# A three-pass graph network: three message blocks per node group, z kept transposed, and float32 edge products in pass one

**Profile.** The page is one execution under the profiler, slowest core; times in us unless marked ns, Lnnn a source line. Parts: engine busy times, 40 slices in busy tenths (PEclk is TensorE's granted clock), DMA queues, the critical chain, the costliest instruction groups (busy, mean ns, idle before and its releaser), DMA issues. The chain is left out here.

```text
span 1745.5 us, 45395 instructions
## 1 busy us (share of the span) xinstructions
PE 1610.5 (92%) x11379; PEld 1454.5 (83%) x11406; DVE 1180.2 (68%) x3980; ACT 1030.9 (59%) x2556; POOL 894.8 (51%) x1295
## 2 busy tenths in 40 slices
PE   2799999999959898998589999999999999999997
PEld 1699999999947676766389999999999999999986
DVE  3788888888727687878546666666666666666665
ACT  0466666666527676777545666666666666666655
POOL 4587777778368666663074443333333333333211
PEclk9899999999969999999899999999999999999999
DMA  2599999999859999999754444444444444444431
GB/s 74 140 305 296 310 309 309 307 305 312 288 163 279 293 292 292 311 305 291 210 173 126 139 134 141 135 137 135 135 135 135 135 135 135 135 136 138 129 114 61
DMA packets 422667, 350.59 MB, mean 201 GB/s; under 512 B 46544, under 2 KB 350354, under 8 KB 422578
## 3 DMA queue, kind: packets, MB, share of 16 engines
q1 hardware_dynamic: 268738, 206.70, 39.0%
q10 hardware_dynamic: 135024, 104.30, 18.4%
q0 software_dynamic: 18816, 38.57, 8.1%
HBM read 207.83 MB, written 141.56 MB: 200 GB/s over the span
## 5 line engine op out<-in xcount | busy, mean ns | idle before, releaser
L915 POOL TENSOR_TENSOR node_in<-node_in,b2b_bc 128x512 f32<-128x512 f32 x98 | 126.4, 1290 | 468.1 <-PE banks L946 468.0
L370 POOL DMA_INDIRECT erows<-x_tab,src_now x196 | 202.8, 1035 | 74.6 <-issue 45.2
L370 POOL DMA_INDIRECT erows<-in_x_dram,src_now x196 | 206.4, 1053 | 50.7 <-issue 45.2
L503 ACT ACTIVATE std<-mv,eps 128x4 f32<-128x4 f32 x196 | 58.1, 297 | 289.6 <-DVE mv L494 198.9
L370 POOL DMA_INDIRECT erows<-y_tab,src_now x196 | 199.6, 1018 | 47.1 <-issue 45.5
L334 ACT ACTIVATE part<-banks,omu_mean 128x128 f32<-128x128 f32 x392 | 122.5, 363 | 162.1 <-PE banks L304 104.6
L1065 DVE TENSOR_TENSOR aggT_lo<-banks,aggT_hi 128x512 fp32r<-128x512 f32 x98 | 67.8, 692 | 148.8 <-ACT aggT_hi L1025 148.8
L1049 DVE TENSOR_TENSOR edgeT_lo<-banks,edgeT_hi 128x512 fp32r<-128x512 f32 x98 | 67.8, 692 | 139.8 <-ACT edgeT_hi L1008 139.8
L523 ACT ACTIVATE done<-val,nmr,rstd 128x128 f32<-128x128 f32 x392 | 161.0, 491 | 0.0
L346 DVE SCALAR_TENSOR_TENSOR mess<-banks,u_mean,part 128x128 f32<-128x128 f32 x392 | 118.8, 344 | 56.2 <-ACT part L334 55.2
L994 PE MATMUL banks<-w2b,node_hid 128*128 128x128 f32 x784 | 151.4, 275 | 1.0 <-DVE val L1061 1.0
(11 more groups left out here) (185 smaller groups left out, 5004.8 us busy)
## 6 DMA issues: line engine op xcount, KB each, us to landing
window<-messages SPq DMA_DIRECT2D x784, 64.0 KB
window<-messages SPq DMA_DIRECT2D x392, 65.0 KB
node_in<-in_x_dram SPq DMA_DIRECT2D x98, 256.0 KB, 4.2
x_tab<-val ACTq DMA_DIRECT2D x98, 256.0 KB
z_tab<-done ACTq DMA_DIRECT2D x98, 256.0 KB
node_in<-z_tab ACTq DMA_DIRECT2D x98, 256.0 KB
y_tab<-done ACTq DMA_DIRECT2D x98, 256.0 KB
node_in<-y_tab SPq DMA_DIRECT2D x98, 256.0 KB, 2.6
```

The costliest lines, as they stand in the source:

```text
L370: pool.indirect_dma_start(erows[:, g.slot(8), v, :], None, table, IndirectOffsetOnAxis(ap=src_now[:, g.slot(8), v:v + 1], axis=0), bounds_ ...
L915: pool.tensor_tensor(node_in[:, n.slot(8), :, :], node_in[:, n.slot(8), :, :], b2b_bc[:, :].unsqueeze(1).to_broadcast([P, U, D]), ALU.add) ...
```

**Old kernel.**

| | before |
|---|---|
| median of 3 runs | 1751.06 us (1748.01 to 1755.45) |
| profiled execution, its own time | 1747.66 us |
| its span in the profile | 1745.5 us |
| TensorE (PE) busy | 1610.5 us, 92% |
| VectorE (DVE) busy | 1180.2 us, 68% |
| ScalarE (ACT) busy | 1030.9 us, 59% |
| GpSimd (POOL) busy | 894.8 us, 51% |
| DMA | 350.59 MB, mean 201 GB/s |

**Computes.**

```python
def spline_conv(x, src, dst, u, W, root, bias):
    h = jnp.einsum('nd,kdo->kno', x, W)
    msg = (1.0 - u)[:, None] * h[0][src] + u[:, None] * h[1][src]
    agg = segment_sum(msg, dst) / max(count(dst), 1)
    return agg + x @ root + bias

t = spline_conv(x, src, dst, u, W1, root1, b1)
t = spline_conv(t, src, dst, u, W2, root2, b2)
x = layernorm(x + t)
h = relu(concat([x[src], edge_attr]) @ W1a + b1a) @ W1b + b1b
agg = segment_sum(h, dst) / max(count(dst), 1)
h2 = concat([x, agg, u_glob]) @ W2a + b2a
out = layernorm(x + relu(h2) @ W2b + b2b)
```

**Change tried.**

- A group of 512 nodes takes three message blocks of 128 rows, for 176, 168 and 168 nodes, in place of four for 128 nodes each. Passes one and three sum them by products of 176 or 168 columns on high and low parts of the messages (pass three used float32 products with a one-hot weighted by 1/count; the weight now goes into the messages as they are made, with the bias weighted by GpSimd). Pass two keeps float32 and takes two 128-column products for each block, since a block now spans two tiles.
- Pass one keeps x transposed (xT, copied by ScalarE); GpSimd makes its high part, VectorE the low part. z is made transposed by one 512-column product and stored so; pass two transposes it back into the sum in place of adding it by a 512-column product with the identity.
- z is read and y written in pieces of 2 KB in place of 512 bytes; y lies in memory in another order, for which the sources are worked out once (rows_of_y), and the output is written in pieces of 512 bytes in place of 2 KB.
- The edge products of pass one are one float32 instruction each in place of three split passes, and VectorE's low part of the rows falls away. The inverse count leaves the stored message rows (520 bytes become 516).
- The lag of the node stage in pass two is 10 groups in place of 8, and its blocks are loaded one step earlier.

```diff
+WIDTHS = (176, 168, 168)
+OFFSETS = (0, 176, 344)
+W = len(WIDTHS)
+WIDE = max(WIDTHS)
...
-                            mm = split_product(pe, both, [(rowsT_hi[:, g.slot(2), v * P:(v + 1) * P], rowsT_lo[:, g.slot(2), v * P:(v + 1) * P],
-                                                           self.w_hi[:, :, :].rearrange("p k o -> p (k o)"),
-                                                           self.w_lo[:, :, :].rearrange("p k o -> p (k o)"))])
+                        mm = pe.matmul(both, rowsT[:, g.slot(2), v * P:(v + 1) * P],
+                                       self.w[:, :, :].rearrange("p k o -> p (k o)"), start=True, stop=True)
...
-            def low_T(self, dve, g):
...
-                for t in range(U):
-                    at = sp.snap(regs[(n.c % WINDOW_GROUPS) * U + t], min_val=0, max_val=SUMMED + N - P)
-                    sp.dma_start(buffer[:, n.slot(4), t, :], table[bass.ds(at, P), :]).then_inc(s_win[n.slot(4)], 16)
+                    for t in range(W):
+                        at = sp.snap(regs[(n.c % WINDOW_GROUPS) * W + t], min_val=0, max_val=SUMMED - P)
+                        sp.dma_start(buffer[:, n.slot(4), t, :], table[bass.ds(at, P), :]).then_inc(s_win[n.slot(4)], 16)
+        def windows(joined):
+            return (W, OFFSETS, WIDTHS) if joined else (U, [t * P for t in range(U)], [P] * U)
...
-        def make_onehot(dve, n, iota, s_ag, out):
+        def make_onehot(dve, n, iota, s_ag, out, joined):
             if n.follows(2):
                 dve.wait_ge(s_ag, n.back(2).done(1))
-            return dve.tensor_tensor(out[:, n.slot(2), :, :], iota[:, :].unsqueeze(1).to_broadcast([P, U, P]),
-                              rel_all[:, bass.ds(n.number * U, U)].unsqueeze(2).to_broadcast([P, U, P]), ALU.is_equal)
-        def make_weighted_onehot(dve, n, iota, s_oh, s_ag):
-            if n.follows(2):
-                dve.wait_ge(s_ag, n.back(2).done(1))
-            for t in range(U):
-                d = dve.tensor_scalar(onehot[:, n.slot(2), t, :], iota[:, :], rel_all[:, bass.ds(n.number * U + t, 1)],
-                                      inv_all[:, bass.ds(n.number * U + t, 1)], ALU.is_equal, ALU.mult)
-            d.then_inc(s_oh, 1)
-        def spread(b, t):
-            return b[:, :].rearrange("o (u t q) -> o t u q", u=U, t=U)[:, t, :, :]
+            count, width = iota.shape[1], iota.shape[2]
+            rel = rel_all[:, bass.ds(n.number * W, W)] if joined else node_col[:, :].to_broadcast([P, U])
+            return dve.tensor_tensor(out[:, n.slot(2), 0:count * width].rearrange("p (t q) -> p t q", t=count), iota,
+                                     rel.unsqueeze(2).to_broadcast([P, count, width]), ALU.is_equal)
+        def every_window(iota, count):
+            return iota.unsqueeze(1).to_broadcast([P, count, iota.shape[1]])
+        def in_order(t):
+            return t.rearrange("p t (j u) -> p u (t j)", u=U)
...
+        def high_windows(pool, n, buffer, joined):
+            count = windows(joined)[0]
+            return pool.tensor_copy(window_hi[:, n.slot(2), 0:count, :], buffer[:, n.slot(4), 0:count, 0:D])
+        def low_windows(dve, n, buffer, joined):
+            count = windows(joined)[0]
+            return dve.tensor_tensor(window_lo[:, n.slot(2), 0:count, :], buffer[:, n.slot(4), 0:count, 0:D],
+                                     window_hi[:, n.slot(2), 0:count, :], ALU.subtract)
...
-                        pool.wait_ge(s_win[n.slot(4)], n.landed(16 * U, 4))
-                        pool.tensor_tensor(rel_all[:, bass.ds(n.number * U, U)], window1[:, n.slot(4), :, DEST],
-                                           starts[:, bass.ds(n.number * U, U)], ALU.subtract)
-                        pool.tensor_copy(inv_all[:, bass.ds(n.number * U, U)], window1[:, n.slot(4), :, INV])
-                        pool.tensor_copy(window_hi[:, n.slot(2), :, :], window1[:, n.slot(4), :, 0:D]).then_inc(s_dr, 1)
+                        pool.wait_ge(s_xT, n.done(1))
+                        pool.wait_ge(s_win[n.slot(4)], n.landed(16 * windows(edges and nodes)[0], 4))
+                        pool.tensor_tensor(rel_all[:, bass.ds(n.number * W, W)], window1[:, n.slot(4), 0:W, DEST],
+                                           starts[:, bass.ds(n.number * W, W)], ALU.subtract)
+                        high_windows(pool, n, window1, edges and nodes)
+                        pool.tensor_copy(nodeT_hi[:, n.slot(2), :], xT[:, n.slot(4), :]).then_inc(s_hi, 1)
...
-                        pe.wait_ge(s_oh, n1.done(1))
-                        for t in range(U):
-                            pe.matmul(spread(sums, t), window_hi[:, n1.slot(2), t, :], onehot_r[:, n1.slot(2), t, :], start=False, stop=False)
-                            mm = pe.matmul(spread(sums, t), window_lo[:, n1.slot(2), t, :], onehot_r[:, n1.slot(2), t, :],
-                                           start=False, stop=(t == U - 1))
+                        count, offsets, widths = windows(edges and nodes)
+                        columns = sums[:, :].rearrange("o (u q) -> o u q", u=U)
+                        hot = onehot_r[:, n1.slot(2), 0:count * widths[0]].rearrange("p (t u q) -> p t u q", t=count, u=U)
+                        for t in range(count):
+                            at, nq = offsets[t] // U, widths[t] // U
+                            for part in (window_hi, window_lo):
+                                mm = pe.matmul(columns[:, :, at:at + nq], part[:, n1.slot(2), t, :], hot[:, t, :, 0:nq],
+                                               start=False, stop=(t == count - 1 and part is window_lo))
                         mm.then_inc(s_ag, 1)
...
-                        for u in range(U):
-                            mm = pe.matmul(tiles(bank[7])[:, u, :], x1T[:, n2.slot(2), u * P:(u + 1) * P], r2[:, :], start=True, stop=True)
-                        mm.then_inc(s_r2, 1)
+                        pe.matmul(bank[7][:, :], r2[:, :], x1T[:, n2.slot(2), :], start=True, stop=True).then_inc(s_r2, 1)
...
-                            act.wait_ge(s_ag, n.back(2).done(1))
+                        if n.follows(4):
+                            act.wait_ge(s_z, n.back(4).done(1))
                         act.wait_ge(s_T, n.done(1))
-                        act.activation(nodeT_hi[:, n.slot(2), :], bank[3][:, :], ACT.Copy).then_inc(s_hi, 1)
+                        act.activation(xT[:, n.slot(4), :], bank[3][:, :], ACT.Copy).then_inc(s_xT, 1)
...
-                        dve.tensor_tensor(z[:, n3.slot(4), :, :], tiles(bank[7]), node_in[:, n3.slot(8), :, :], ALU.add).then_inc(s_z, 1)
+                        dve.tensor_tensor(in_order(z[:, n3.slot(4), :, :]), tiles(bank[7]),
+                                          xT[:, n3.slot(4), :].rearrange("p (u j) -> p u j", u=U), ALU.add).then_inc(s_z, 1)
                     e.mixed(dve, g.back(2), u_mean if joined else u_all)
-                    e.low_T(dve, g)
                     if n.real():
-                        dve.wait_ge(s_dr, n.done(1))
-                        make_onehot(dve, n, node_iota_u, s_ag, onehot_r)
-                        dve.tensor_tensor(window_lo[:, n.slot(2), :, :], window1[:, n.slot(4), :, 0:D], window_hi[:, n.slot(2), :, :],
-                                          ALU.subtract).then_inc(s_oh, 1)
+                        iota, count = (node_iota_u, W) if joined else (tile_iota_u, U)
                         dve.wait_ge(s_hi, n.done(1))
-                        dve.tensor_tensor(nodeT_lo[:, n.slot(2), :], bank[3][:, :], nodeT_hi[:, n.slot(2), :], ALU.subtract).then_inc(s_lo, 1)
+                        make_onehot(dve, n, every_window(iota[:, :, :].rearrange("p u q -> p (u q)"), count), s_ag, onehot_r, joined)
+                        low_windows(dve, n, window1, joined)
+                        dve.tensor_tensor(nodeT_lo[:, n.slot(2), :], xT[:, n.slot(4), :], nodeT_hi[:, n.slot(2), :], ALU.subtract).then_inc(s_lo, 1)
...
-            LAG = 8
+            LAG = 10
...
+                    load_windows(sp, n.back(-3), messages[1], window, s_win, s_ag, e.s_put if joined else None)
                     e.store(sp, g.back(3))
-                    load_windows(sp, n.back(-2), messages[1], window, s_win, s_ag, e.s_put if joined else None)
...
-                        pe.matmul(sums[:, :], ident[:, :], node_in[:, n.slot(8), :, :].rearrange("p u f -> p (u f)"),
-                                  start=False, stop=False)
-                        for t in range(U):
-                            mm = pe.matmul(tiles(sums)[:, t, :], onehot[:, n.slot(2), t, :], window[:, n.slot(4), t, :],
-                                           start=False, stop=(t == U - 1))
+                        for u in range(U):
+                            pe.matmul(tiles(sums)[:, u, :], node_in[:, n.slot(8), u, :], ident[:, :], start=False, stop=False, is_transpose=True)
```

(108 more changed lines are left out.)

209 lines of the change are left out of this document (112 added, 97 removed).

**Effect.** Change in run time: -1.7%.

| | before | after |
|---|---|---|
| median | 1751.22 us of 4 runs (1748.01 to 1755.45) | 1721.67 us of 4 runs (1720.27 to 1723.29) |
| ratio | | 0.983, 95% interval 0.9807 to 0.9853 |
| span of the profiled execution | 1745.5 us | 1718.4 us |

The change makes the kernel 29.5 us faster. Where one stage ends and the next begins can be read from first and last starts of single lines. Kernel before (columns: operation, count, shortest/median/longest duration in ns, first and last start in us): VectorE's sum for z ends pass one, ScalarE's normalisation from the banks ends pass two, its copy of the edge rows opens pass three and its copy of the node rows opens the node stage.

The account below looks back on a forecast made before the run. TensorE was taken to bound passes one and three, full DMA engines pass two. Pass one zero, 18 and 19 us off, 12 on: 25 us less than 1751, predicting 1726 us, range 1694 to 1762.

Parts of the forecast that it names:

- the 12 us set aside for the lag, the setup and pass one: Whole kernel: guessed losses of 8 us for longer lag and setup and 4 us for uneven waits in pass one.
- Pass one comes out even: Pass one, TensorE: cheaper window products (0.84 to about 0.70 us) offset dearer float32 edge products (0.90 against 0.77); sum zero.
- the 0.70 counted: Pass one, TensorE: six split window products in place of eight were to take about 0.70 us a group, from 0.84.
- the chain that the forecast named as its danger: Pass one, slower case: ScalarE, GpSimd, VectorE chain exposed by 0.6 us in 98 groups, 59 us, about 1785 us; slower 0.14.
- Pass two wins 18 us, since the DMA is full and loses a sixteenth of the bytes and the small pieces: Pass two: DMA loses one block of four and 512-byte pieces of z and y; 18 us counted of at most 31.
- TensorE's idle 31 us: Pass two: TensorE's idle 9% of some 345 us, taken as the most that lighter DMA could win.
- A longer lag and setup cost 8 us, a guess: Longer lag and setup may cost 8 us, counted against the gains of passes two and three.
- Pass three wins 0.13 to 0.27 us in 98 groups, 19 us: Pass three, TensorE sets the pace: four float32 products (0.90 us) become six split ones (0.63 to 0.77), 19 us off.

**Why the prediction was right.**

The forecast was 1726 us, 25 us less than before; measured were 1721.67 against 1751.22 us, ratio 0.983 (0.9807 to 0.9853). **The main cause:** two passes had each one full or nearly full resource, and the change lightened exactly that. In pass two it was the bytes: a node group moves 960 KB in place of 1024 (z 256, y 256, messages written 128, rows gathered 128, blocks 192 for 256), at 296 GB/s against 300, and the pass took 12.8 us less in the profiled pair (10 to 30 us less over all executions with the old and the new pass); with the fourth block of 64 KB loaded again, and nothing else, the kernel took 1742.55 us, 20.9 more. In pass three it was TensorE: its window products (the sums of the message blocks) take 0.64 us a group in split form for 0.89 in float32, and the pass became 13.2 us shorter; with those products in float32 again, on the same three blocks, the pass was 11.8 us longer and the kernel took 1733.79 us.

That the total came so close is in part luck. Passes two and three won 12.8 and 13.2 us in the profiles where 18 and 19 were forecast, and the 12 us set aside for the lag, the setup and pass one did not appear as a loss; the two misses cancel.

- *Pass one comes out even.* Right in the time: the last z stands at 487.2 us in both. Two terms of it are shown. The float32 edge products cost TensorE 0.12 us a group, and put alone into the kernel before they made it slower, 1761.99 us, ratio 1.0046 (1.0025 to 1.0067). The six window products took 0.64 us, less than the 0.70 counted. By these terms TensorE's sum for a group is some 0.1 us smaller, yet its step stayed at 4.3 us: the 0.1 us stands just ahead of its products on the high and low parts of x (from the transposes of the gathered rows to the first of these products it took 0.14 us before and 0.23 after, means of 47 and 46 groups). The trace shows what they wait for: GpSimd, which now also makes the high part of x, has no gap left but that of issuing. GpSimd in one group of pass one after, from one copy of the sources to the next:

```profile
300.41 0.17 POOL L362 COPY src_now<-src_all 128x2 int32 x1
300.75 1.48 POOL L373 DMA_INDIRECT erows<-in_x_dram,src_now  x1 [0.16 <-issue]
302.53 1.01 POOL L373 DMA_INDIRECT erows<-in_x_dram,src_now  x1 [0.30 <-issue]
303.57 0.20 POOL L662 TENSOR_TENSOR rel_all<-window_rows,starts 128x3 f32 x1
303.71 0.51 POOL L538 CAST window_hi<-window_rows 128x384 fp32r<-128x384 f32 x1
304.16 0.60 POOL L665 CAST nodeT_hi<-node_hid 128x512 fp32r<-128x512 f32 x1
304.71 0.17 POOL L362 COPY src_now<-src_all 128x2 int32 x1
```

  These instructions fill 4.30 us (300.41 to 304.71). From 200 to 400 us GpSimd waits for another engine once, for 1.1 us, where before it waited 19.0 us for message blocks; its step, 3.68 to 5.32 us before, is now 4.18 to 4.32 in all but one group. VectorE waits for the cast of x in every group, and TensorE now and then for VectorE, once 0.61 us in the lines below (waits between 200 and 400 us: total, times, longest):

```profile
POOL erows L373 <- issue: 21.2, 92, 0.3
DVE onehot_r L470 <- POOL nodeT_hi L665: 47.5, 47, 1.8
```

```profile
302.44 0.50 PE L277 MATMUL banks<-nodeT_hi,r_hi 128*128 128x512 f32 x1 [0.61 <-DVE nodeT_lo L766]
```

  By the trace, then, the chain that the forecast named as its danger (ScalarE's copy of x, GpSimd's copy, VectorE's three operations) did form, and it cost what TensorE had gained rather than the 59 us feared. The added copy is not the whole reason: GpSimd's two indirect transfers of a group also grew, together by 0.39 us (1239 ns each for 1045 on average), and no run shows why. That a lighter GpSimd would make pass one shorter was not tried.

- *Pass two wins 18 us, since the DMA is full and loses a sixteenth of the bytes and the small pieces.* Right in the bytes, wrong in the pieces, and the 18 was a guess: TensorE's idle 31 us, cut down because VectorE makes a larger one-hot. TensorE waited for that one-hot for only 1.3 us in 180. With z and y in 512-byte pieces again the kernel took 1719.05 us, ratio 0.98 (0.9764 to 0.9836), not slower than with 2 KB: the DMA engines show more busy time, 1.03 for 0.97, and deliver 301 GB/s for 296. The share of busy time was no measure of what the pieces cost; the rate was. The Trainium skill (DMA: Bandwidth & Descriptors, Specifications) gives 512 bytes as the least transfer for full rate; this agrees, with 301 GB/s where z and y moved in 512 bytes beside 296 where they moved in 2 KB.

- *A longer lag and setup cost 8 us, a guess.* The step that failed: counted as a pure cost. The node stage of pass two, now 10 groups behind the edges for 8, does begin 6.2 us later than before (538.0 against 531.8), but with the lag back at 8 the kernel took 1718.94 us, no different. The longer lag is paid back inside the pass. Of a setup cost nothing shows: the first z of pass one stands at 79.7 us, against 79.8.

- *Pass three wins 0.13 to 0.27 us in 98 groups, 19 us.* The price of a group was right: the step went from 8.67 to 8.42 us, and 18.6 us were won between the first and the last node copy. The 19 us came down to 13.2 because the forecast left out the ends of the pass, where TensorE is not the one that sets the pace. At the start nine groups of edges run with no node work, and there GpSimd's line of gathers is the limit; the new bias product stands in it (kernel after):

```profile
863.79 1.06 POOL L373 DMA_INDIRECT erows<-y_tab,src_now  x1 [0.15 <-issue]
865.16 1.00 POOL L373 DMA_INDIRECT erows<-y_tab,src_now  x1 [0.30 <-issue]
866.18 0.62 POOL L939 TENSOR_TENSOR b1b_mean<-b1b_bc,inv_all 128x256 f32<-128x256 f32 x1
866.74 0.18 POOL L362 COPY src_now<-src_y 128x2 int32<-128x2 int32 x1
867.08 1.07 POOL L373 DMA_INDIRECT erows<-y_tab,src_now  x1 [0.15 <-issue]
```

  The first transfers of two groups in the kernel before:

```profile
871.89 1.02 POOL L370 DMA_INDIRECT erows<-y_tab,src_now  x1 [0.15 <-POOL src_now L359]
...
874.56 1.02 POOL L370 DMA_INDIRECT erows<-y_tab,src_now  x1 [0.15 <-POOL src_now L359]
```

  A group takes 3.29 us there (863.79 to 867.08) for 2.67 before (871.89 to 874.56). The fill grew by 4.6 us, and with that product cut to two columns it was 2 to 3 us shorter. Right behind the fill TensorE waits for the low part of the first blocks, which the float32 form did not need (kernel after):

```profile
895.27 0.35 PE L1003 MATMUL banks<-onehot_r,window_hi 128*128 128x176 f32 x1 [2.95 <-DVE window_lo L542]
```

  Counted from the first edge copy to the third node copy, the entry into pass three went from 39.7 to 46.5 us. With the products in float32 again it took 41.2, with the bias product cut to two columns 42.5; both take work from GpSimd's line, and their savings overlap. From there to the last node copy 20.8 us were won. At the other end, where node groups run without edges, TensorE waits for that low part again (waits of the kernel after from 900 to 1700 us: total, times, longest):

```profile
PE banks L1003 <- DVE window_lo L542: 6.4, 5, 1.9
```

  These five waits lie in the last groups. The kernel before waited for 5.0 us at this place in its last groups, so they take back little: what was given back is the entry, 6.8 us, and 0.8 at the end.

**What to carry to other kernels.**

Read each stage's full resource and price a change only against that one: half of this gain came from 64 KB fewer bytes where transfers were full, the other from 0.25 us fewer on TensorE where TensorE was full, and the pieces of 2 KB and the longer lag, which changed neither the bytes nor TensorE's work, gave nothing that shows. For transfers, judge by GB/s and by bytes, not by the busy share. And count the ends of a pass apart from its middle: an instruction that is hidden in the steady state is paid for in the fill, where another engine leads.

**What the runs showed of the hardware.**

- A split (float32r) product of 128 rows took 0.105 us at 128 columns (0.84 us for eight), 0.107 at 168 to 176 (0.64 for six) and about 0.12 to 0.13 at 256 (0.77 for six): between 128 and 176 columns the width cost 0.002 us, so that fewer and wider products gained nearly the whole of an instruction.
- VectorE's sum of 128x512 for z took 691 ns when written in order and 1081 ns when written with a stride of four elements. The Trainium skill (SBUF — State Buffer, section "Door 1: The DMA port swizzle") says that consecutive accesses in one 16-byte line run at full rate and each step to a new line pays; four float32 elements are 16 bytes, so each element written falls into a new line, and 1081 ns for 691 agrees with that. The same passage puts the stride that is free at 4 float32; at a stride of exactly four the measurement shows a cost. The source of one operand changed as well, and the stride was not tried alone.
- In pass one the first of GpSimd's two indirect transfers in a group took 1.48 us after the change and the second 1.01 in most groups, 1.04 and 1.33 in every eighth (mean of both 1239 ns, 1045 before). The cause was not tried.
